# One gather a slot, two small copies on ScalarE, a reordered start of the last layer and a 32 by 32 block product in a four-layer attention kernel

## The chip, the cores and the metric

The kernel runs on one core of one Trainium2 chip. The metric is the device time of one execution in microseconds; less is better. Before the change, three runs took 1251.98, 1257.38 and 1260.51 us, median 1257.38 us.

## What is computed

The input x (8 batches of 256 rows, 256 wide) passes through four layers. Each adds a cross-attention and then a feed-forward part to x, after a row-wise normalisation. Layers 0, 2 and 3 have an attention of 16 heads of width 16 over 77 context keys (layer 1 has a small MLP over the context in its place); layers 1 and 2 end in a mixture of 8 experts, of which a row uses two (layer 1) or one (layer 2); layer 3 ends in an int8 product.

```python
def _L2_xattn_ref(q, k, v, W, b, mask):
    ...
    scores = jnp.einsum('bhqd,bhkd->bhqk', qh, kh) / jnp.sqrt(jnp.asarray(dh, q.dtype))
    ...
    attn = jax.nn.softmax(scores, axis=-1)
    out = jnp.einsum('bhqk,bhkd->bhqd', attn, vh)
    ...
    return out @ W.T + b
...
x = x + _L1_ffn_ref(_layernorm(x, axis=-1), L1_ffn_w_router, L1_ffn_w1, L1_ffn_w2, L1_ffn_w3)
x = x + _L2_xattn_ref(_layernorm(x, axis=-1), ctx_1024, ctx_1024, L2_xattn_W, L2_xattn_b, mask_BxS2_if0)
x = x + _L2_ffn_ref(_layernorm(x, axis=-1), ...)
x = x + _L3_xattn_ref(_layernorm(x, axis=-1), ctx_1024, ctx_1024, L3_xattn_Wq, L3_xattn_Wk, L3_xattn_Wv, L3_xattn_Wo)
```

## The kernel before

Each engine has its own written-out program; semaphores tie them together. Stages follow each other: setup, a0 (attention of layer 0), f0, m1, r1 (routing), e1 (experts of layer 1), a2 (attention of layer 2), r2, s2, e2 (experts of layer 2), a3 (attention of layer 3) and q3. The change touches the three attentions, `attention(stage)` in each engine's part. Stages a2 and a3 are fed by experts, so their attention first fetches the experts' rows back.

An attention works on 32 units: 8 batches, two groups of 8 heads, two tiles of 128 queries. It is a software pipeline over slots, four slots (`UNITS`) to a batch, and every engine executes its part of slot s in program order. For unit s:

- TensorE, `scores(s)` (L1349): four products, each with 32 rows of the array and a PSUM bank of its own. In a0 and a3 the queries of the next batch (L1301) come once in four slots, in a2 there are none.
- VectorE, `biased_scores(s)`: copy with bias (L951, in a3 L947), then the row maximum (L955).
- GpSimd (POOL): adds the negative maximum (L538). ScalarE: the exponential (L736), one slot later.
- VectorE, `reciprocal_sums(s-2)`: sum (L963) and reciprocal (L965), two slots later.
- GpSimd in the same slot: LB, a copy of the left-over keys (L523), and rsx, the reciprocals spread over the head width (L525).
- TensorE, `transposes(s-2)`, last in its slot: four transposes of the weights (L1358), one of LB (L1359), one of rsx (L1360), all into one pair of PSUM banks, for which the previous evacuation must be over. ScalarE evacuates them to PT (L750).
- TensorE, `values(s-3)`: the product with the left-over keys (L1370) and four with the first 128 of the 154 keys of a head pair (L1372). VectorE scales the outputs of two units at a time (L974).

Two heads share a row of 154 keys; 128 are transposed directly, and the other 26 are the left-over keys. Four head pairs give 4 times 26 = 104 left-over rows, which L1370 multiplies as one 128 by 128 product with a masked matrix VL.

Once a batch come the output projection (TensorE L1293), the residual sum (VectorE L873) with its row statistics (L880, L885), GpSimd's `deviations_and_shifts` (L473 to L484), ScalarE's normalisation (L695), four transposes of rows (L1271) and their evacuation (L702).

In a2 and a3 a batch's rows are also fetched: GpSimd starts indirect DMAs (L501), two per tile in a2 (four a batch), one per tile in a3 (two a batch), all in one slot, `gather_slot(b)` = 4b - 8, ahead of GpSimd's other work of that slot and into one buffer YG, so that it waits for `gathered_used` of the batch before. Two slots later VectorE adds them (L929 in a2, L932 in a3), with row statistics, deviations, normalisation and transposes behind.

Ahead of a3, TensorE makes keys (L1278), values (L1285) and, in `value_blocks(2, i)`, the rearranged values (L1314), which VectorE copies out of PSUM (L905, then L912 and L914); the attention's slots come after that. SP's queue loads the weights of layer 2's experts from the second batch's input transposes in a2 on.

Of the kernel before, what the change touches and what calls it, by code (L numbers as in the profile page):

```python
# [15 lines left out]
P = 128  # L16
# [51 lines left out]
def build(nc, a):  # L68
    with ExitStack() as ctx:
# [20 lines left out]
        LB = sb("LB", [P, 2, CHUNKS * LEFT])  # L90
# [33 lines left out]
        def carve(sizes, at=0):  # L124
            views = []
            for n in sizes:
# [34 lines left out]
        YG = dict(a2=WE[:, (E - 1) * EW:(E - 1) * EW + 2 * T * D].rearrange("p (t k d) -> p t k d", k=2, d=D),  # L161
                  a3=WE[:, EW:EW + T * D].rearrange("p (t k d) -> p t k d", k=1, d=D))
# [57 lines left out]
        gathered = sem("gathered"); gathered_used = sem("gathered_used")  # L220
# [39 lines left out]
        def gather_slot(b):  # L260

            return UNITS * b - 8
# [18 lines left out]
        def slots_of(stage):  # L281

            return range(gather_slot(0) if stage in FED_FROM else 0, transpose_slot(B - 1) + 1)
# [20 lines left out]
        GATHERED = dict(a2=0, a3=16 * TOPK["e1"] * NT)  # L304
# [162 lines left out]
        def _(pool):  # L467
# [27 lines left out]
            def gather(stage, b):  # L495

                fed = FED_FROM[stage]
                after(pool, gathered_used, FED[stage] + b if b else 0)
                for t in range(T):
                    for k in range(TOPK[fed]):  # L500
                        pool.indirect_dma_start(YG[stage][:, t, k], None, a[BUFS[fed][1]][:, :],  # L501
                                                bass.IndirectOffsetOnAxis(ap=slot_u[:, k, b * T + t:b * T + t + 1], axis=0)
                                                ).then_inc(gathered, 16)

            def attention(stage):
                layer, norms, shifts, order = LAYER[stage], NORM[stage], SHIFT[stage], ORDER[stage]
                u0 = NU * layer
                for s in slots_of(stage):
                    b, j = divmod(s, UNITS)
                    bg = batch_at(gather_slot, s)  # L510
                    if bg is not None and stage in FED_FROM:
                        gather(stage, bg)
# [4 lines left out]
                    if 2 <= s < NU + 2:  # L517
# [5 lines left out]
                        pool.tensor_copy(LB[:, q].rearrange("p (c i) -> p c i", i=LEFT), left)  # L523
# [10 lines left out]
                    if 0 <= s < NU:  # L534
# [3 lines left out]
                        pool.tensor_tensor(sc, sc, spread(mx[:, q], SK), ALU.add).then_inc(shifted, 1)  # L538

# [10 lines left out]
            pool.memset(leftrows[:, :], 0.0)  # L550
            pool.memset(XT[:, :, :, 0:1], 0.0)
            pool.iota(iota_i[:, :], pattern=[[1, SLOTS["e1"]]], base=0, channel_multiplier=0)
            for e in range(E):
# [14 lines left out]
                               pattern=[[-LEFT, CHUNKS], [0, 2]], channel_multiplier=1)  # L568
# [295 lines left out]
        def _(dve):  # L864
# [362 lines left out]
            for i in range(B // 2):  # L1227
                value_blocks(2, i)
# [36 lines left out]
        def _(pe):  # L1265
# [52 lines left out]
            def attention(stage):  # L1318
# [305 lines left out]
```

## Time and profile before

| what | us |
|---|---|
| runs: median (lowest to highest) | 1257.38 (1251.98 to 1260.51) |
| the profiled execution's own time | 1259.21 |
| its span, first to last instruction | 1257.5 |
| TensorE busy | 950.5 (76%) |
| VectorE busy | 580.4 (46%) |
| GpSimd busy | 417.5 (33%) |
| ScalarE busy | 399.7 (32%) |

The profile is of one execution. Busy shares are averages over stages with different limits: a0 lies at 45 to 182 us, a2 at 533 to 730 us, a3 at 995 to 1215 us. A row of the timeline gives start, duration, engine, line, operation, what was written and read, and in square brackets how long the engine had been idle before it and what ended that wait. PE is TensorE's matrix products, PEld its weight loads, DVE VectorE, ACT ScalarE, POOL GpSimd. The granted clock of TensorE (PEclk) is a share of 2.4 GHz: 1.00 is 2.4 GHz, 0.50 is 1.2 GHz, and between them lies a stretch with both.

### The profile page before, as it was taken

Reading aid. Unit: us, or ns where it says so; the run is one execution under the profiler, and the core shown is the slowest. Engines: PE = TensorE matmul, PEld = TensorE weight load, DVE = VectorE, ACT = ScalarE, POOL = GpSimd, SP = SyncE. Lnnn points to the kernel's source line nnn. Section 1 sums busy time; section 2 is a strip of 40 time slices with the busy share of each in tenths; the row PEclk is TensorE's granted clock in tenths of the full one; section 3 lists DMA queues with packets and bytes.
Section 4 is the critical chain, followed back from the end, with each engine's and each line's share of the span. In section 5 each row is a group of like instructions: output and inputs, shape, how many; then the busy total and the mean of one; then the engine's idle time right before and its main releaser. Section 6 shows DMA issues by size and latency. Waiting matters only on the chain. (4 is left out here: it accounts for less than half of the span.)

```text
span 1257.5 us, 17575 instructions
## 1 busy us (share of the span) xinstructions
PE 950.5 (76%) x4999; PEld 638.8 (51%) x5000; DVE 580.4 (46%) x1233; ACT 399.7 (32%) x740; POOL 417.5 (33%) x802
## 2 busy tenths in 40 slices
PE   7688849674279999817677759997999967777832
PEld 5466537541157777614455515664666644555520
DVE  4688726554132222246677632221121146666727
ACT  4355423221013332213344512221222224455510
POOL 5556635330740000056656502110000035544413
PEclk9799869976569999955767968998999977776865
DMA  5870010000221212138100020002111100000001
GB/s 160 284 252 1 1 43 4 2 7 1 92 72 59 66 60 65 61 102 319 34 17 18 1 101 26 25 17 63 51 42 47 44 17 12 15 9 10 1 0 67
DMA packets 60176, 71.16 MB, mean 57 GB/s; under 512 B 8171, under 2 KB 51923, under 8 KB 60115
## 3 DMA queue, kind: packets, MB, share of 16 engines
q1 hardware_dynamic: 55507, 57.81, 13.9%
q0 software_dynamic: 4608, 12.59, 3.0%
q8 instruction: 32, 0.52, 0.2%
q14 instruction: 29, 0.24, 0.1%
HBM read 45.73 MB, written 24.64 MB: 56 GB/s over the span
## 5 line engine op out<-in xcount | busy, mean ns | idle before, releaser
L1527 PE MATMUL PS<-WE,tmp 128*128 x496 | 184.5, 515 | 0.0
L1178 DVE TENSOR_TENSOR tmp<-PS,tmp 128x352 f32<-128x352 f32 (+1 forms) x78 | 47.4, 608 | 259.7 <-ACT tmp L837 259.7
L501 POOL DMA_INDIRECT WE<-ys,slot_u x48 | 47.2, 982 | 345.7 <-DMA ys<-tmp 333.8
L538 POOL TENSOR_TENSOR tmp<-tmp,small 128x616 f32<-128x616 f32 x96 | 116.7, 1216 | 113.5 <-DVE small L955 113.1
L750 ACT ACTIVATE tmp<-PS 128x768 f32<-128x768 f32 x96 | 77.9, 811 | 172.2 <-PE PS L1360 171.5
L1527 PEld LDWEIGHTS PS<-WE,tmp 128*128 128x128 f32 x496 | 91.0, 193 | 59.6 <-issue 35.3
L1358 PE MATMUL PS<-ident,tmp 128*128 128x128 f32 x384 | 73.8, 325 | 56.7 <-POOL rsx L525 56.3
L837 ACT ACTIVATE tmp<-PS 128x352 f32<-128x352 f32 (+1 forms) x78 | 41.4, 531 | 218.0 <-PE PS L1527 218.0
L1547 PE MATMUL PS<-WE,tmp 128*128 (+1 forms) x418 | 101.0, 380 | 2.1 <-DVE tmp L1190 2.1
L1271 PE MATMUL PS<-ident,XN 128*128 128x128 f32 x240 | 49.6, 343 | 68.1 <-ACT XN L695 54.1
L1358 PEld LDWEIGHTS PS<-ident,tmp 128*128 128x128 f32 x384 | 53.2, 166 | 76.1 <-POOL rsx L525 69.6
L1293 PE MATMUL PS<-W,tmp 128*128 128x256 f32 x320 | 87.0, 424 | 3.6 <-ACT XT L702 2.3
L630 POOL DMA_INDIRECT xs<-tmp,slot_u x48 | 46.6, 971 | 122.8 <-DVE tmp L1165 113.0
L1370 PE MATMUL PS<-tmp,VL 128*128 128x128 f32 x192 | 55.6, 378 | 38.3 <-ACT tmp L750 31.3
L955 DVE TENSOR_REDUCE small<-tmp 128x8 f32<-128x616 f32 x96 | 76.3, 795 | 10.0 <-issue 1.4
L1547 PEld LDWEIGHTS PS<-WE,tmp 128*128 128x128 f32 (+1 forms) x418 | 74.7, 190 | 10.9 <-issue 3.4
L963 DVE TENSOR_REDUCE small<-tmp 128x8 f32<-128x616 f32 x96 | 75.0, 781 | 6.3 <-issue 2.7
L1271 PEld LDWEIGHTS PS<-ident,XN 128*128 128x128 f32 x240 | 33.2, 173 | 86.9 <-issue 77.4
L1293 PEld LDWEIGHTS PS<-W,tmp 128*128 128x128 f32 x320 | 65.4, 212 | 19.5 <-issue 10.2
L736 ACT ACTIVATE tmp<-tmp 128x616 f32<-128x616 f32 x96 | 68.3, 712 | 20.7 <-POOL tmp L538 20.3
L695 ACT ACTIVATE XN<-X,SHIFTS,RSTDS 128x256 f32<-128x256 f32 x88 | 47.7, 592 | 72.9 <-POOL SHIFTS L484 72.9
L951 DVE TENSOR_TENSOR tmp<-PS,tmp 128x616 f32<-128x616 f32 x64 | 50.2, 785 | 40.2 <-PE PS L1349 40.2
(200 smaller groups left out, 1618.8 us busy)
## 6 DMA issues: line engine op xcount, KB each, us to landing
tmp<-xs SPq DMA_DIRECT2D x62, 128.0 KB, 2.0
ys<-tmp SPq DMA_DIRECT2D x62, 128.0 KB, 1.7
xs<-WE SPq DMA_DIRECT2D x4, 1536.0 KB, 9.5
WE<-in_L_w SPq DMA_DIRECT2D x16, 352.0 KB
WE<-in_L_rgT SPq DMA_DIRECT2D x8, 512.0 KB
WE<-in_L_ruT SPq DMA_DIRECT2D x8, 512.0 KB
WE<-in_L_rdT SPq DMA_DIRECT2D x8, 512.0 KB
X<-in_x SPq DMA_DIRECT2D x8, 256.0 KB, 6.9
```

Of the source, the lines that this page charges most:

```text
L538: pool.tensor_tensor(sc, sc, spread(mx[:, q], SK), ALU.add).then_inc(shifted, 1)
L736: act.activation(SC[:, k % 4], SC[:, k % 4], ACT.Exp, scale=FAR if stage == "a3" else 1.0).then_inc(exp_done, 1)
L750: act.activation(PT[:, u % 4], PT_PSUM, ACT.Copy).then_inc(pt_ready, 1)
L951: dve.tensor_tensor(sc.rearrange("p (c h k) -> p c h k", c=CHUNKS, k=SK), S_PSUM.rearrange("p c (h k) -> p c h k", k=SK), bias, ALU.add).t ...
L955: dve.tensor_reduce(mx[:, k % 2], sc.rearrange("p (h k) -> p h k", h=HG), AX.X, ALU.max, negate=True).then_inc(max_ready, 1)
L963: dve.tensor_reduce(sm[:, q], SC[:, k % 4].rearrange("p (h k) -> p h k", k=SK), AX.X, ALU.add)
L1271: last = pe.transpose(PS[:, BANK_X, g * S + t * P:g * S + (t + 1) * P], src[:, t, g * P:(g + 1) * P], ident[:, :])
L1293: last = pe.matmul(PS[:, bank, t * D:(t + 1) * D], left[:, c, t * P:(t + 1) * P], right[:, c], start=c == 0, stop=c == G - 1)
L1358: pe.transpose(PT_PSUM[:, c * P:(c + 1) * P], p[:, c * PAIR:c * PAIR + P], ident[:, :])
L1370: pe.matmul(PS[:, BANK_OT, cols], VL[:, b * G + g], p[:, CHUNKS * P:(CHUNKS + 1) * P], start=True, stop=False)
L1527: last = pe.matmul(PS[:, 2 * q + k, 0:F], XS[:, q, c], w, start=c == 0, stop=c == G - 1)
L1547: last = pe.matmul(PS[:, 6, 0:D], HT[0:n, q, c], w, start=c == 0, stop=c == chunks - 1)
```

## The change

Four things change.

- **One gather a slot.** The gathers of a batch start in slots 4b - 11 to 4b - 8, one a slot in a2 and one every second slot in a3, each at the end of GpSimd's slot, behind L538. YG has two buffers (in a2 the second lies in the unused query buffer), and a gather waits for the add of the batch before the last.
- **Small copies on ScalarE.** In a2 alone, ScalarE makes LB and rsx, behind its exponential and ahead of its evacuations.
- **The last layer's first rows early.** In a3, `value_blocks(2, i)` moves from ahead of the attention to its slot 0, on TensorE and VectorE, so that the adds, normalisations and transposes of the first batches come ahead of it.
- **Left-over keys in blocks.** LB becomes 128 wide, 32 columns for each head pair (26 used, 6 zero), and L1370's 128 by 128 product becomes four products of 32 rows by 32 columns on the diagonal of the array, all into one PSUM bank, each in its own 32 partitions. A memset of PSUM at each attention's start goes.

```diff
-        LB = sb("LB", [P, 2, CHUNKS * LEFT])
+        LB = sb("LB", [P, 2, P])
...
-        def gather_slot(b):
+        def gather_slot(b, t, k, K):
 
-            return UNITS * b - 8
+            return UNITS * b - 11 + t * 2 + k * (2 // K)
...
-            def gather(stage, b):
+            def gathers(stage, s):
 
                 fed = FED_FROM[stage]
-                after(pool, gathered_used, FED[stage] + b if b else 0)
-                for t in range(T):
-                    for k in range(TOPK[fed]):
-                        pool.indirect_dma_start(YG[stage][:, t, k], None, a[BUFS[fed][1]][:, :],
...
+                K = TOPK[fed]
+                for b in range(B):
+                    for t in range(T):
+                        for k in range(K):
+                            if gather_slot(b, t, k, K) == s:
+                                after(pool, gathered_used, FED[stage] + b - 1 if b >= 2 else 0)
+                                pool.indirect_dma_start(
+                                    YG[stage][b % 2][:, t, k], None, a[BUFS[fed][1]][:, :],
...
-                    if 2 <= s < NU + 2:
+                    if 2 <= s < NU + 2 and stage != "a2":
...
-                        pool.tensor_copy(LB[:, q].rearrange("p (c i) -> p c i", i=LEFT), left)
+                        pool.tensor_copy(LB[:, q].rearrange("p (c i) -> p c i", i=2 * DH)[:, :, 0:LEFT], left)
...
                         pool.tensor_tensor(sc, sc, spread(mx[:, q], SK), ALU.add).then_inc(shifted, 1)
+                    if stage in FED_FROM:
+                        gathers(stage, s)
...
+                    if 2 <= s < NU + 2 and stage == "a2":
+                        k = s - 2
+                        u, q = u0 + k, k % 2
+                        after(act, pt_psum, u - 1 if k >= 2 else 0)
+                        act.wait_ge(exp_done, u + 1)
+                        left = SC[:, k % 4].rearrange("p (c n) -> p c n", n=PAIR)[:, :, P:PAIR]
+                        act.activation(LB[:, q].rearrange("p (c i) -> p c i", i=2 * DH)[:, :, 0:LEFT], left, ACT.Copy)
+                        act.wait_ge(rsum_ready, u + 1)
+                        act.activation(rsx[:, q].rearrange("p (h d) -> p h d", d=DH), spread(rs[:, q], DH), ACT.Copy).then_inc(rsx_ready, 1)
...
-                dve.memset(PT_PSUM[3 * P // 4:P, CHUNKS * P:(CHUNKS + 1) * P], 0.0)
-                dve.drain()
                 for s in slots_of(stage):
+                    if s == 0 and stage == "a3":
+                        for i in range(B // 2):
+                            value_blocks(2, i)
...
-                    pe.transpose(PT_PSUM[0:n, CHUNKS * P:(CHUNKS + 1) * P], LB[:, k % 2], ident[:, :])
+                    pe.transpose(PT_PSUM[:, CHUNKS * P:(CHUNKS + 1) * P], LB[:, k % 2], ident[:, :])
...
-                    pe.matmul(PS[:, BANK_OT, cols], VL[:, b * G + g], p[:, CHUNKS * P:(CHUNKS + 1) * P], start=True, stop=False)
+                    for c in range(CHUNKS):
+                        at = slice(2 * DH * c, 2 * DH * (c + 1))
+                        pe.matmul(PS[at, BANK_OT, cols], VL[at, b * G + g, at], p[at, CHUNKS * P:(CHUNKS + 1) * P],
+                                  start=True, stop=False)
...
                 for s in slots_of(stage):
+                    if s == 0 and stage == "a3":
+                        for i in range(B // 2):
+                            pe.wait_ge(v_ready, B // 2 + i + 1)
+                            value_blocks(2, i)
                     if s == 0 and stage != "a2":
                         queries(0)
+                    if s == 0 and stage == "a3":
+                        pe.wait_ge(blocks_ready, 12)
...
-            for i in range(B // 2):
-                pe.wait_ge(v_ready, B // 2 + i + 1)
-                value_blocks(2, i)
-            pe.wait_ge(blocks_ready, 12)
             attention("a3")
```

## Rows read from the trace of the kernel before

**Rows 1.** Windows of a2: stretch, length, busy time of each engine, clock.

```profile
core 0: us, PE busy (x) PEld busy (x) DVE busy (x) ACT busy (x) POOL busy (x), PEclk, DMA share, GB/s
574.00:685.00 111.00, 83.85 (x564) 56.40 (x560) 76.20 (x150) 42.69 (x68) 71.81 (x132) 0.66 0.23 81
685.00:712.00 27.00, 20.65 (x205) 14.57 (x206) 23.13 (x45) 16.14 (x25) 17.91 (x36) 1.00 0.01 2
```

**Rows 2.** Waits of 574 to 685 us: waiter, releaser, total us, times, longest.

```profile
PE PS L1358 <- POOL rsx L525: 22.6, 8, 4.4
```

**Rows 3.** Timeline of GpSimd, first gather of a burst and the copy behind it.

```profile
640.85 1.04 POOL L501 DMA_INDIRECT WE<-ys,slot_u  x1 [0.15 <-issue]
...
645.87 0.29 POOL L525 COPY rsx<-small 128x128 f32<-128x128 f32 x1
```

**Rows 4.** Timeline of VectorE over one batch's four slots of a2.

```profile
648.66 0.80 DVE L951 TENSOR_TENSOR tmp<-PS,tmp 128x616 f32<-128x616 f32 x1 [4.12 <-PE PS L1349]
...
652.41 0.80 DVE L951 TENSOR_TENSOR tmp<-PS,tmp 128x616 f32<-128x616 f32 x1 [1.09 <-PE PS L1349]
...
666.40 0.20 DVE L965 RECIPROCAL small<-small 128x8 f32<-128x8 f32 x1
```

**Rows 5.** Timeline of TensorE's products in the slot behind that burst, a2.

```profile
646.22 1.12 PE L1358 MATMUL PS<-ident,tmp 128*128 128x128 f32 x4 [4.41 <-POOL rsx L525]
...
648.66 0.80 PE L1370 MATMUL PS<-tmp,VL 128*128 128x128 f32 x2
649.39 0.66 PE L1372 MATMUL PS<-tmp,WE 128*32 128x128 f32 x8
649.98 1.12 PE L1358 MATMUL PS<-ident,tmp 128*128 128x128 f32 x4
```

**Rows 6.** Timeline of TensorE's products in one slot of a0.

```profile
127.80 0.60 PE L1358 MATMUL PS<-ident,tmp 128*128 128x128 f32 x4
...
129.52 0.49 PE L1370 MATMUL PS<-tmp,VL 128*128 128x128 f32 x2 [0.43 <-ACT tmp L750]
129.94 0.43 PE L1372 MATMUL PS<-tmp,WE 128*32 128x128 f32 x8
130.78 0.65 PE L1358 MATMUL PS<-ident,tmp 128*128 128x128 f32 x4 [0.42 <-POOL rsx L525]
```

**Rows 7.** Timeline of TensorE: output projections of two batches of a2.

```profile
657.80 1.99 PE L1293 MATMUL PS<-W,tmp 128*128 128x256 f32 x8
...
680.40 3.44 PE L1293 MATMUL PS<-W,tmp 128*128 128x256 f32 x8
```

**Rows 8.** Groups by line, ScalarE: count, busy us, mean ns, idle before.

```profile
L736 ACT ACTIVATE tmp<-tmp 128x616 f32<-128x616 f32 x96 | 68.3, 712 | 20.7 <-POOL tmp L538 20.3
...
L695 ACT ACTIVATE XN<-X,SHIFTS,RSTDS 128x256 f32<-128x256 f32 x88 | 47.7, 592 | 72.9 <-POOL SHIFTS L484 72.9
...
L846 ACT ACTIVATE tmp<-PS 96x128 f32<-96x128 f32 x39 | 10.6, 272 | 0.0
```

**Rows 9.** Timeline, start of a2: a gather, the add behind it, first maxima.

```profile
548.64 0.95 POOL L501 DMA_INDIRECT WE<-ys,slot_u  x1 [0.30 <-issue]
551.46 1.83 DVE L929 SCALAR_TENSOR_TENSOR X<-WE,gate,X 128x256 f32<-128x256 f32 x4 [8.58 <-DMA WE<-ys,slot_u]
...
561.18 2.39 POOL L538 TENSOR_TENSOR tmp<-tmp,small 128x616 f32<-128x616 f32 x2
```

**Rows 10.** Timeline, start of a3: last value copy, first add, queries, scores.

```profile
1006.67 0.69 DVE L905 COPY WE<-PS 77x512 f32<-77x512 f32 x1 [1.04 <-PE PS L1285]
...
1015.55 0.76 DVE L932 TENSOR_TENSOR X<-X,WE 128x256 f32<-128x256 f32 x2 [0.15 <-issue]
...
1022.40 3.75 PE L1301 MATMUL PS<-XT,W 128*128 128x256 f32 x8 [0.78 <-ACT XT L702]
...
1029.05 0.90 PE L1349 MATMUL PS<-KBD,tmp 32*128 32x154 f32 x8 [2.90 <-ACT tmp L715]
```

**Rows 11.** Waits of 1066 to 1157 us, in a3.

```profile
PE PS L1358 <- POOL rsx L525: 9.6, 7, 2.1
```

More of the change, by code:

```diff
@@ L160, in build @@
         XR, YO, XD = (f.rearrange("p (u d) -> p u d", d=D) for f in (XRf, YOf, XDf))
-        YG = dict(a2=WE[:, (E - 1) * EW:(E - 1) * EW + 2 * T * D].rearrange("p (t k d) -> p t k d", k=2, d=D),
-                  a3=WE[:, EW:EW + T * D].rearrange("p (t k d) -> p t k d", k=1, d=D))
+        YG = dict(a2=(WE[:, (E - 1) * EW:(E - 1) * EW + 2 * T * D], QTf[:, 0:2 * T * D]),
+                  a3=(WE[:, EW:EW + T * D], WE[:, EW + T * D:EW + 2 * T * D]))
+        YG = {stage: [f.rearrange("p (t k d) -> p t k d", t=T, d=D) for f in pair] for stage, pair in YG.items()}
         shared_w = [W[:, 2 * k:2 * k + 2].rearrange("p a g d -> p (a g d)") for k in range(2)]
@@ L219, in build @@
         xt2_psum = sem("xt2_psum")
-        gathered = sem("gathered"); gathered_used = sem("gathered_used")
+        gathered = [sem(f"gathered{i}") for i in range(2)]; gathered_used = sem("gathered_used")
         tri_ready = sem("tri_ready")
@@ L281, in slots_of @@
         def slots_of(stage):
-            return range(gather_slot(0) if stage in FED_FROM else 0, transpose_slot(B - 1) + 1)
+            return range(gather_slot(0, 0, 0, 1) if stage in FED_FROM else 0, transpose_slot(B - 1) + 1)
         def norm_order(stage):
@@ L509, in attention @@
                     b, j = divmod(s, UNITS)
-                    bg = batch_at(gather_slot, s)
-                    if bg is not None and stage in FED_FROM:
-                        gather(stage, bg)
                     bi = batch_at(in_deviations_slot, s)
@@ L550, in _ @@
             pool.memset(leftrows[:, :], 0.0)
+            pool.memset(LB[:, :, :], 0.0)
             pool.memset(XT[:, :, :, 0:1], 0.0)
@@ L576, in _ @@
                                pattern=[[DH, HG]], channel_multiplier=-1)
-            pool.affine_select(out=left_pairs, in_=left_pairs, compare_op=ALU.is_ge, fill=0.0, base=LEFT - 1,
-                               pattern=[[LEFT, CHUNKS], [0, 2]], channel_multiplier=-1)
+            pool.affine_select(out=left_pairs, in_=left_pairs, compare_op=ALU.is_ge, fill=0.0, base=2 * DH - 1,
+                               pattern=[[2 * DH, CHUNKS], [0, 2]], channel_multiplier=-1)
             pool.affine_select(out=firstrows[:, :], in_=firstrows[:, :], compare_op=ALU.not_equal, fill=1.0, base=SK,
@@ L920, in add_gathered @@
                 K = TOPK[FED_FROM[stage]]
-                dve.wait_ge(gathered, GATHERED[stage] + 16 * K * T * (b + 1))
+                dve.wait_ge(gathered[b % 2], GATHERED[stage] + 16 * K * T * (b // 2 + 1))
                 dve.drain()
@@ L926, in add_gathered @@
                     for t in range(T):
-                        x, y = X[:, b * T + t], YG[stage][:, t, k]
+                        x, y = X[:, b * T + t], YG[stage][b % 2][:, t, k]
                         if stage == "a2":
@@ L1575, in _ @@
             pe.wait_ge(kt_ready, 2 * G)
-            for i in range(B // 2):
-                pe.wait_ge(v_ready, B // 2 + i + 1)
-                value_blocks(2, i)
-            pe.wait_ge(blocks_ready, 12)
             attention("a3")
```

14 lines of the change are left out of this document (7 added, 7 removed).

## The prediction

> **What bounds the kernel now.** I read the windows by stage first, then the waits inside the slow stretch, then the timeline of each engine there.
>
> The windows of a2 hold the main finding. From 574 to 685 us, while gathers are issued, five batches take 111 us, 22.2 us each; from 685 to 712 us, with no gather left, two batches take 27 us, 13.5 us each [rows 1]. No engine is full in the slow stretch: TensorE is busy 84 of 111 us, at a mean clock of 0.66, VectorE 76, GpSimd 72. So engines wait for each other in turn. In the fast stretch the clock is 1.00.
>
> The waits of the slow stretch name the place: TensorE stood 22.6 us before its transposes, waiting for GpSimd's rsx, in waits of up to 4.4 us [rows 2]. The timeline shows why. GpSimd's burst of four gathers begins at 640.85, and rsx, queued behind it, begins at 645.87: 5.0 us for the burst and the short left copy, some 1.25 us a gather [rows 3]. TensorE's transposes start at 646.22 after 4.41 us of idling [rows 5]; the next scores follow them, so VectorE stands 4.12 us too [rows 4]. And the transposes behind the stall take 1.12 us, against 0.60 to 0.65 in a0 [rows 5, 6], which is about the ratio of the two clock levels, 1.2 and 2.4 GHz: the stall also puts TensorE on the lower one.
>
> What would set the pace without the burst is in VectorE's rows. From 648.66 to the end of the reciprocal at 666.60 it does one batch's work in 17.94 us, of which 1.09 us is a wait for scores [rows 4]: 16.85 us of own work.
>
> **The change part by part.** The sum is made against the profiled execution's own 1259.2 us (span 1257.5); it lies 1.8 us above the median of 1257.4.
>
> *Gathers in a2, steady part.* The same four gathers remain, 1.25 us each, but each stands at the end of its slot, behind L538; the next piece in GpSimd's queue is mostly the next slot's L538, which needs a maximum that VectorE makes a slot later. GpSimd was busy 72 us of 111, 14.4 a batch [rows 1], and loses two copies a unit, so it has room. They land two slots ahead of the add, some 8 us. SP's expert weights, whose start hangs on the second batch's input transposes, move up with the stage and still share the queues with the first gathers; the two slots cover that, and what a late landing would cost is a wait ahead of the add on VectorE, part of the slow end below.
>
> So the stall goes, and three loops remain, each per batch:
>
> - VectorE: 16.85 us, as above.
> - TensorE with the evacuation: from one set of transposes to the point where the next could start, 130.78 less 0.42 of waiting less 127.80 = 2.56 us at the high clock [rows 6] and 649.98 - 646.22 = 3.76 us at the low one [rows 5]. Four of them, an output projection of 1.99 or 3.44 us [rows 7] and two sets of row transposes, priced as the L1358 rows of the same form at 0.65 or 1.12: 13.5 us or 20.7 us.
> - ScalarE with TensorE, which is new: the copies of unit k stand behind the exponential of unit k+1 and ahead of the transposes of k. From transposes to PT ready 1.72 us [rows 6] or 2.44 us [rows 5], the exponential 0.71, and two copies. ScalarE has no such copy in the trace; the nearest row is 96 by 128 at 0.27 [rows 8], and GpSimd's rsx copy takes 0.29 [rows 3]. I take 0.27 each. That is 2.97 or 3.69 a slot; four slots and four normalisations of 0.59 [rows 8] make 14.3 or 17.1 us.
>
> At the high clock VectorE is the longest and hides the other two. I take 17.9 us, VectorE's work and one wait of the size still seen for scores (1.09). Ends: 16.85 (no wait left), 20.7 (TensorE at the low clock throughout). Gain: 5 times (22.2 - 17.9) = 21.5 us, between 7.5 and 26.8.
>
> *a2's last two batches* run at 13.5 us. ScalarE's loop, with two normalisations, is 13.1 there, so the moved copies cost nothing by it, hidden behind VectorE; uncovered they would cost 8 times 0.27, 2 us. I take 0.
>
> *a2's start.* The second batch's add begins at 551.46, 1.87 us after its last gather's issue ended at 549.59 [rows 9]. With two buffers, two of its four gathers go right behind the first four and two remain behind the first batch's deviations: 2 times 1.25 = 2.5 us earlier. L538's first pair at 561.18, now behind a third burst, gains a little more. I take 3, between 2.5 and 4.5.
>
> *a3's start.* The first add stands at 1015.55, though VectorE ended its last value copy at 1007.36 [rows 10]; in between lie the value blocks, 8.2 us. The add moves to about 1007.9, behind the cast alone, 7.7 us earlier, and with it the first rows' transposes, which put the queries at 1014.7. But now the value blocks stand ahead of the queries. They can start when the row transposes end, 0.78 us ahead of that (the queries' own wait for XT) [rows 10], and last the same 8.2 us, so the queries start near 1022.1 and not at 1022.40. What is won besides: the scores start 2.90 us after the queries end (1026.15), because ScalarE takes the second batch's normalisation first; that is over by then, and I leave 0.8 for the queries' evacuation, an estimate a little above the 0.71 of the exponential [rows 8]. Together 0.3 + 2.1 = 2.4 us, between 0 (VectorE comes late to the blocks, because the second add is now ahead of them) and 7.7.
>
> *a3's gathers.* The waits for rsx come to 9.6 us there, in seven waits [rows 11]. One of two gathers still stands just ahead of rsx in a slot where TensorE waits, the other moves to a slot where TensorE is at the queries. I take 3 us, between 0 and 5 times 1.25 = 6.
>
> *Left-over blocks.* From the left-over product to the next four products it is 0.42 us at the high clock [rows 6] and 0.73 at the low one [rows 5]. Eight instructions of 32 by 32 are not in the trace; nearest are the eight of 128 by 32 (L1372), four products in separate columns, which take 0.59 to the next start at the low clock [rows 5] and 0.42 at the high one (129.94 to 130.36) [rows 6]. By these the change is 0 at the high clock and -0.14 at the low. In a0 (high clock) I take 0, in a3 half of its 32 units at the low one, 2 us; in a2 it hides behind VectorE. From below, blocks that run wholly inside the following products save up to 0.42 a unit over a0's and a3's 64 units, 27 us; from above, blocks that run one after the other cost as much as four left-over products, 1.68 us in place of 0.42. I take the L1372 rows because both split the array into pieces with output partitions of their own.
>
> Against that the Trainium skill, in "TensorEngine Tiling (Array Packing)", section "Gotcha 1: PSUM Pressure", says that different row tiles cannot use one PSUM bank at the same time. The scores give each row tile a bank of its own and the products of L1372 share one row tile, so no run here shows four row tiles in one bank; by that rule the sum would take the upper price, and the time would be the third rival's.
>
> The wider LB transposes and the memset that goes are under 0.2 us a stage.
>
> Sum: 21.5 + 0 + 3 + 2.4 + 3 + 2 = 31.9 us; 1259.2 - 31.9 = **1227 us**.
>
> **The rivals.**
>
> *TensorE stays at the low clock in a2.* It is busy 84 of 111 us now; with shorter waits it should leave the low clock, as from 685 us on. If waits behind the adds still put it there, its loop of 20.7 us is the bound: 5 times 2.8 us more, 1241 us.
>
> *A wait in the place of the removed one.* rsx of unit k now waits for the exponential of k+1, hence for GpSimd's L538, some 1.2 us each [rows 9]. Should the maxima come late, ScalarE's low-clock loop grows by L538 in each slot: 17.1 + 4 times 1.2 = 21.9, and a2's steady part gains nothing: 1248 us. Against it: VectorE's order gives most maxima more than a slot's lead. It decides from a loop of about 20 us on.
>
> *The blocks run one after the other.* Then 1.26 us more a unit in a0, 40 us; in a3, half the units at the low clock, where four products of 0.73 cost 2.19 more, 55 us; and none of the 2 gained: about 1324 us, slower. It decides from some 0.5 us a unit, where 32 us over 64 units are used up. For it: four row tiles in one bank, unseen here. Against it: L1372's four share a bank without a queue.
>
> *Everything overlaps.* The blocks flow into the next products, half of 0.42 saved over 64 units, 13 us, and a2 runs at 16.85 us, 5 us more: 1209 us.
>
> **How the numbers follow.** Forecast 0.50 (1218 to 1238: 17.0 to 19.0 us a batch in a2 is 4.5 us less or 5.5 more, and 5 us either way for the small terms), low clock 0.20, replaced wait 0.12, blocks in sequence 0.08, everything overlapping 0.10. A measurement of this kernel can tell about 1% from no change, so faster means below 1245. That holds for the forecast, the overlapping case and 0.17 of the low clock's 0.20: 0.77. Within 1%: the replaced wait and the rest of the low clock, 0.15. Slower: 0.08. The range leaves out the blocks in sequence and the far ends: 1207, the overlapping case less 2, to 1248, the replaced wait.
>
> **What would show it.** In the profile after: in a2, no two gathers in a row on GpSimd between L538s, no wait of 4 us of TensorE for rsx, five batches of about 18 us, VectorE busy over 85% of them, the clock above 0.85; ScalarE's copies near 0.27. L1370's eight instructions should reach L1372 within 0.45 us at the high clock. a3's first scores should come 2 to 3 us sooner after the last expert. It is wrong if transposes in a2 wait as long as before, for ScalarE now, if a batch with gathers takes over 20 us, or if a slot of a0 grows by more than 0.2 us.

## The result and the profile after

The changed kernel takes 1209.07 us, median of 4 runs (1206.34 to 1210.15), against 1254.68 us of the kernel before in the same comparison: a ratio of 0.9629, 95% interval 0.9584 to 0.9675. In a second comparison it took 1210.10 us, ratio 0.9648 (0.9617 to 0.9678). The forecast was 1227 with a range of 1207 to 1248: the direction and the range hold, the forecast itself is 18 us too high, and the time is that of the rival in which everything overlaps (1209).

The profiled execution after took 1210.15 us (span 1208.4), 49.1 us of span less than the one before. Most lines of the listing moved by 2 to 16: L538 is L540 now, L501 is L505, L525 is L527 (GpSimd) and L750 (ScalarE, a2), L1358 is L1371, L1370 is L1385, L1372 is L1388, L1301 is L1314, L1314 (value blocks) is L1327.

The windows of the kernel after, in the columns of [rows 1]: a0 from the first to the last of GpSimd's maxima adds, a2 with gathers, a2's last two batches, a3 from its fourth to its last unit.

```profile
47.00:156.20 109.20, 91.12 (x1013) 62.08 (x1011) 89.14 (x166) 58.18 (x92) 69.41 (x130) 0.96 0.38 130
565.40:648.60 83.20, 64.79 (x684) 41.02 (x684) 74.83 (x151) 51.87 (x108) 60.74 (x89) 0.89 0.34 120
648.60:676.10 27.50, 21.10 (x230) 13.46 (x230) 22.32 (x44) 17.92 (x39) 14.98 (x21) 0.88 0.00 1
1012.60:1143.60 131.00, 105.83 (x992) 70.56 (x991) 99.41 (x192) 78.53 (x126) 71.75 (x148) 0.84 0.04 10
```

Five batches of a2 with gathers take 83.2 us, 16.65 each, where they took 110.4 (22.07 each; 22.2 by the round window of [rows 1]). VectorE is busy 74.8 of 83.2 us, 90%, and the clock is 0.89 where it was 0.66.

GpSimd's timeline in a2, and the waits of that window, which answer to [rows 3] and [rows 2]:

```profile
598.49 1.22 POOL L540 TENSOR_TENSOR tmp<-tmp,small 128x616 f32<-128x616 f32 x1
599.86 1.04 POOL L505 DMA_INDIRECT tmp<-ys,slot_u  x1 [0.15 <-issue]
601.63 1.21 POOL L540 TENSOR_TENSOR tmp<-tmp,small 128x616 f32<-128x616 f32 x1 [0.73 <-DVE small L969]
603.00 0.97 POOL L505 DMA_INDIRECT tmp<-ys,slot_u  x1 [0.16 <-issue]
```

```profile
PE PS L1371 <- ACT rsx L750: 10.0, 15, 1.1
...
DVE tmp L965 <- PE PS L1362: 1.5, 2, 1.2
```

Each gather lies in a gap between two of GpSimd's maxima adds. TensorE's longest wait for rsx is 1.1 us where it was 4.4. VectorE waits for scores twice in five batches, 1.5 us in all. In the kernel before, over the same window as [rows 2], that wait was:

```profile
DVE tmp L951 <- PE PS L1349: 26.7, 11, 4.5
```

So about 25 of the 27 us that these batches gained are VectorE's waits for scores.

The left-over blocks at the high clock (a0) and at the low one (a3), which answer to [rows 6] and [rows 5]:

```profile
127.45 0.27 PE L1372 MATMUL PS<-ident,LB 128*128 128x128 f32 x1
127.56 0.27 PE L1373 MATMUL PS<-ident,rsx 128*128 128x128 f32 x1
...
128.74 0.42 PE L1385 MATMUL PS<-tmp,VL 32*32 32x128 f32 x8 [0.43 <-ACT tmp L764]
129.09 0.42 PE L1388 MATMUL PS<-tmp,WE 128*32 128x128 f32 x8
...
1032.77 0.65 PE L1385 MATMUL PS<-tmp,VL 32*32 32x128 f32 x8
1033.35 0.66 PE L1388 MATMUL PS<-tmp,WE 128*32 128x128 f32 x8
```

From the first block to the next products it is 0.35 us (128.74 to 129.09), where the single product took 0.42; at the low clock 0.58, where it took 0.73. All 32 units of a0 show 0.35 or 0.58.

The start of a3, which answers to [rows 10]:

```profile
980.15 1.09 PE L1284 MATMUL PS<-ident,XN 128*128 128x128 f32 x4 [6.14 <-ACT XN L700]
981.03 1.92 PE L1327 MATMUL PS<-WE,firstrows 77*128 77x256 f32 x4
982.74 1.91 PE L1327 MATMUL PS<-WE,leftrows 77*128 77x256 f32 x4
...
994.69 2.92 PE L1314 MATMUL PS<-XT,W 128*128 128x256 f32 x8
998.38 0.54 PE L1362 MATMUL PS<-KBD,tmp 32*128 32x154 f32 x8 [0.78 <-ACT tmp L720]
```

TensorE stands 6.14 us for the first rows and then does the value blocks at the low clock, 1.71 us apart; the queries start 13.66 us behind the first of them.

Where the 49.1 us went, from the start times of VectorE's scores (L951 and L965 in a2) and of the first gathers in both traces:

| stretch | before | after | gain | in the sum |
|---|---|---|---|---|
| a0, first to last unit | 110.9 | 109.2 | 1.7 | 0 |
| a0's last unit to a2's first gather | 377.2 | 374.5 | 2.7 | 0 |
| a2, first gather to fourth unit | 37.8 | 34.5 | 3.2 | 3 |
| a2, five batches with gathers | 110.4 | 83.2 | 27.1 | 21.5 |
| a2, last two batches | 28.4 | 29.5 | -1.1 | 0 |
| a3, first gather to fourth unit | 44.9 | 45.5 | -0.6 | 2.4 |
| a3, fourth to last unit | 147.4 | 131.0 | 16.4 | 5 |
| the rest | | | -0.3 | 0 |

### The profile page after: what moved, and what is told of

Same layout as the page of the kernel before. It is cut to its first block and busy times, and to the rows that moved or that the text cites. A ratio compares the mean times of both kernels' runs of the same rounds, so it can differ in the third digit from the quotient of the medians.

```text
span 1208.4 us, 18723 instructions
## 1 busy us (share of the span) xinstructions
PE 919.9 (76%) x5575; PEld 607.7 (50%) x5576; DVE 578.3 (48%) x1230; ACT 412.9 (34%) x804; POOL 403.8 (33%) x739
## 5 line engine op out<-in xcount | busy, mean ns | idle before, releaser
L540 POOL TENSOR_TENSOR tmp<-tmp,small 128x616 f32<-128x616 f32 x96 | 116.5, 1214 | 107.3 <-DVE small L969 104.0
L505 POOL DMA_INDIRECT WE<-ys,slot_u x32 | 32.5, 1016 | 341.2 <-DMA ys<-tmp 335.3
L1371 PE MATMUL PS<-ident,tmp 128*128 128x128 f32 x384 | 69.6, 311 | 40.1 <-POOL rsx L527 21.8
L1306 PE MATMUL PS<-W,tmp 128*128 128x256 f32 x320 | 81.9, 405 | 3.5 <-ACT XT L707 2.3
L1371 PEld LDWEIGHTS PS<-ident,tmp 128*128 128x128 f32 x384 | 49.5, 157 | 58.7 <-POOL rsx L527 30.5
L1284 PEld LDWEIGHTS PS<-ident,XN 128*128 128x128 f32 x240 | 33.1, 172 | 86.3 <-issue 76.7
L1385 PE MATMUL PS<-tmp,VL 32*32 32x128 f32 x768 | 45.5, 312 | 40.5 <-ACT tmp L764 36.1
L1306 PEld LDWEIGHTS PS<-W,tmp 128*128 128x128 f32 x320 | 62.1, 201 | 17.7 <-issue 9.5
L846 ACT ACTIVATE tmp<-PS 128x256 f32<-128x256 f32 x62 | 23.8, 383 | 125.1 <-PE PS L1537 125.1
```

What stands on the lines that cost most here:

```text
L1284: last = pe.transpose(PS[:, BANK_X, g * S + t * P:g * S + (t + 1) * P], src[:, t, g * P:(g + 1) * P], ident[:, :])
L1306: last = pe.matmul(PS[:, bank, t * D:(t + 1) * D], left[:, c, t * P:(t + 1) * P], right[:, c], start=c == 0, stop=c == G - 1)
L1371: pe.transpose(PT_PSUM[:, c * P:(c + 1) * P], p[:, c * PAIR:c * PAIR + P], ident[:, :])
L1385: pe.matmul(PS[at, BANK_OT, cols], VL[at, b * G + g, at], p[at, CHUNKS * P:(CHUNKS + 1) * P], start=True, stop=False)
```

## The experiments

Each kernel is the kernel before or the changed kernel with the edit shown. The table has every run: medians, ratios to the kernel before in the same comparison, and two stretches of the table above from the profiled execution.

| kernel | us | ratio (95%) | a2, five batches | a3, fourth to last unit |
|---|---|---|---|---|
| before | 1254 to 1257 | 1 | 110.4 | 147.4 |
| before, gathers alone (e5) | 1217.04 | 0.9711 (0.9685 to 0.9737) | 87.5 | 135.5 |
| before, ScalarE's copies alone (e6) | 1243.47 | 0.9913 (0.9886 to 0.9941) | 96.5 | 145.0 |
| changed | 1209.07 | 0.9629 (0.9584 to 0.9675) | 83.2 | 131.0 |
| changed, again (e13) | 1210.10 | 0.9648 (0.9617 to 0.9678) | 83.2 | 131.1 |
| changed, bursts (e1) | 1239.33 | 0.9866 (0.9841 to 0.9892) | 98.2 | 143.8 |
| changed, GpSimd's copies (e2) | 1212.71 | 0.9666 (0.9641 to 0.9692) | 88.0 | 133.9 |
| changed, one left-over product (e3) | 1219.13 | 0.9694 (0.9668 to 0.9720) | 83.8 | 137.2 |
| changed, value blocks first (e4) | 1205.73 | 0.9600 (0.9577 to 0.9624) | 84.2 | 129.2 |
| changed, blocks twice (e8) | 1203.84 | 0.9586 (0.9557 to 0.9614) | 82.6 | 126.6 |
| e4, add moved (e10) | 1214.13 | 0.9667 (0.9639 to 0.9696) | 84.5 | 143.2 |
| e4, sums early (e11) | 1205.86 | 0.9621 (0.9589 to 0.9653) | 83.2 | 133.4 |
| e11, blocks twice (e12) | 1195.45 | 0.9552 (0.9521 to 0.9582) | 82.7 | 123.3 |
| e12, a0 with one set (e14) | 1193.64 | 0.9528 (0.9503 to 0.9553) | 82.8 | 123.3 |

The changed kernel's two profiled executions agree within 0.1 us in both stretches, so a stretch tells more than a median does; between them a2's last two batches differ, though (29.5 and 28.4 us), so the 1.1 us lost there in the table of gains is no cost of the change. A profile is still one execution: those of e4 and e10 took 2.4 and 5.0 us more than the medians of their kernels.

**The gathers undone (e1).** In the changed kernel the gathers go back to a burst with one buffer. This takes back the placing and the second buffer together; no run separates them. In the kernel before, though, no gather of a2 waited for the buffer: behind the first gather, GpSimd's idle time ahead of one is at most 0.3 us, and none of it ends with VectorE's add.

```diff
-            return UNITS * b - 11 + t * 2 + k * (2 // K)
+            return UNITS * b - 8
...
-                                after(pool, gathered_used, FED[stage] + b - 1 if b >= 2 else 0)
+                after(pool, gathered_used, FED[stage] + b if b else 0)
...
+                    if bg is not None and stage in FED_FROM:
+                        gather(stage, bg)
...
-                    if stage in FED_FROM:
-                        gathers(stage, s)
```

> The changed kernel (1209.07 us) with one part undone: the gathers of a batch are issued together at the head of one slot into one buffer again, as in the kernel before; ScalarE's copies, the 32 by 32 blocks and the moved value blocks stay. Theory A (the placing of the gathers carries most of the gain): in a2 the burst of 5.0 us no longer holds rsx, which is ScalarE's now, but it holds the maxima's add on GpSimd, and the exponential and rsx behind that, so a batch with gathers goes from 16.65 us back to 20 or more (5 batches, 17 us or more); a2's start loses 3.7 us; and in a3 the two gathers ahead of rsx bring back the waits that keep the queries at the low clock (3.15 in place of 2.00 us), about 1 to 2 us a batch, 5 to 10 us. Together 1235 to 1245. Rival B (taking the copies off GpSimd was enough): a2 stays at about 17 us a batch, only the two starts and a3 lose: 1215 to 1220.

It took 1239.33 us, 29 to 30 us more than the changed kernel, a time within theory A. GpSimd's timeline, the windows of a2 and a3, and a3's rows on TensorE:

```profile
610.33 1.04 POOL L501 DMA_INDIRECT WE<-ys,slot_u  x1 [0.16 <-issue]
...
614.19 0.95 POOL L501 DMA_INDIRECT WE<-ys,slot_u  x1 [0.30 <-issue]
615.16 1.22 POOL L538 TENSOR_TENSOR tmp<-tmp,small 128x616 f32<-128x616 f32 x1
```

```profile
569.00:667.00 98.00, 73.22 (x686) 46.95 (x684) 75.94 (x150) 51.08 (x108) 61.60 (x91) 0.78 0.28 98
1030.00:1173.90 143.90, 113.47 (x993) 74.79 (x992) 99.85 (x192) 78.23 (x126) 72.23 (x150) 0.79 0.03 10
```

```profile
L1367 PE MATMUL PS<-ident,tmp 128*128 128x128 f32 x113 | 22.2, 329 | 21.2 <-POOL rsx L525 21.2
L1310 PE MATMUL PS<-XT,W 128*128 128x256 f32 x48 | 19.7, 582 | 0.0
```

In a2 the burst, 4.8 us from 610.33 to 615.16, now stands ahead of the maxima's add, and a batch is back at 19.6 us, a little under theory A's 20. In a3, which has no copy on ScalarE, the stretch grows by 12.8 us, more than its 5 to 10. Here are the two lines that answer to these in the changed kernel:

```profile
L1371 PE MATMUL PS<-ident,tmp 128*128 128x128 f32 x112 | 21.7, 327 | 14.6 <-POOL rsx L527 14.6
...
L1314 PE MATMUL PS<-XT,W 128*128 128x256 f32 x48 | 13.8, 435 | 0.0
```

The waits for rsx grow by 6.6 us (14.6 to 21.2) and the queries, which are the same products in the same number, by 5.9 us (13.8 to 19.7): the mean instruction takes 582 ns in place of 435, as more of them run at the low clock. Together 12.5 of the 12.8. In the kernel before these queries were dearer still, which two lines of its own trace of a3 show:

```profile
L1358 PE MATMUL PS<-ident,tmp 128*128 128x128 f32 x112 | 22.6, 338 | 19.8 <-POOL rsx L525 19.7
L1301 PE MATMUL PS<-XT,W 128*128 128x256 f32 x48 | 21.6, 628 | 0.0
```

**ScalarE's copies undone (e2).**

```diff
-                    if 2 <= s < NU + 2 and stage != "a2":
+                    if 2 <= s < NU + 2:
...
-                        act.activation(LB[:, q].rearrange("p (c i) -> p c i", i=2 * DH)[:, :, 0:LEFT], left, ACT.Copy)
-                        act.wait_ge(rsum_ready, u + 1)
-                        act.activation(rsx[:, q].rearrange("p (h d) -> p h d", d=DH), spread(rs[:, q], DH), ACT.Copy).then_inc(rsx_ready, 1)
```

> The changed kernel (1209.07 us) with GpSimd making the left copy and rsx in a2 again, as in the kernel before; the rest stays. Theory A (one gather a slot is enough): rsx waits behind one gather of 1.0 us at most, VectorE stays without a gap at 16.65 us a batch: within 2 us of the changed kernel, 1207 to 1212. Rival B (both parts are needed): each slot of a2 has a gather ahead of the left copy and rsx, TensorE's transposes wait about 1 us in each, and a batch goes to 19 or 20 us: 5 times 2.5 to 3.5, 1221 to 1227.

1212.71 us, just outside theory A. The five batches take 88.0 us in place of 83.2, 17.6 each, and TensorE's longest wait for rsx is 2.4 us and not 1.1:

```profile
PE PS L1362 <- POOL rsx L527: 12.2, 13, 2.4
```

Neither theory's price is right: the copies are worth 1 us a batch behind spread gathers. In the total, with intervals that overlap, it can't be told from nothing.

**One left-over product (e3).**

```diff
-                    for c in range(CHUNKS):
-                        at = slice(2 * DH * c, 2 * DH * (c + 1))
-                        pe.matmul(PS[at, BANK_OT, cols], VL[at, b * G + g, at], ...
+                    pe.matmul(PS[:, BANK_OT, cols], VL[:, b * G + g], ...
```

> The changed kernel (1209.07 us) with the left-over keys as one 128 by 128 product a unit again (with the 104 columns of the left copy and the memset that go with it). Reading of the traces: the blocks take 0.35 us to the next product at the high clock and 0.58 at the low one, the single product 0.42 and 0.72. Theory A: 0.07 to 0.14 us a unit, in a0 and a3 alone, 64 units, plus what the shorter stretch does to the clock in a0's last output projection (2 us): 1214 to 1220, a0 3 to 4 us longer, a2 unchanged. Rival B (a3's gain of 16.4 us is the blocks'): a3 10 us or more longer, 1223 to 1230. Rival C (worth nothing, as forecast for a0): 1209 to 1211.

1219.13 us, 9 to 10 more: theory A's time, at its upper end, though a0 grows less than the 3 to 4 us that it had. The single product's stretch is back at 0.42 us in a0:

```profile
129.21 0.49 PE L1384 MATMUL PS<-tmp,VL 128*128 128x128 f32 x2 [0.42 <-ACT tmp L763]
129.63 0.43 PE L1386 MATMUL PS<-tmp,WE 128*32 128x128 f32 x8
```

a0 is 1.4 us longer (32 times 0.07 is 2.2), a2's five batches 0.5, a3 6.1. In a3 the mean stretch goes from 0.435 to 0.526 us, 32 times 0.09, 2.9 us; the clock there is 0.81 in place of 0.84, and the rest of the 6.1 goes with it. That the one causes the other was not tried apart.

**The value blocks first again (e4).**

```diff
-                    if s == 0 and stage == "a3":
-                        for i in range(B // 2):
-                            value_blocks(2, i)
...
+            for i in range(B // 2):
+                value_blocks(2, i)
...
             attention("a3")
```

> The changed kernel (1209.07 us) with the value blocks of the last layer ahead of its first rows again. The forecast gave the move 2.4 us: 1211.5 by that. In the traces a3's first scores stand 36.31 us behind the last expert's copy and not 34.36, because the value blocks now run at the low clock (1.91 us a group and not 1.03): by this reading the kernel without the move is 1 to 2 us faster, 1207 to 1208, and the first scores stand 34 to 35 us behind the last expert's copy. The times alone can hardly tell these; the trace from the last expert to the first scores does.

1205.73 us, 3.3 to 4.4 less than the changed kernel, and 1 to 2 below what was expected; the intervals overlap, so the trace decides. TensorE's timeline:

```profile
975.43 1.03 PE L1326 MATMUL PS<-WE,firstrows 77*128 77x256 f32 x4
...
981.48 1.03 PE L1326 MATMUL PS<-WE,leftrows 77*128 77x256 f32 x4
989.25 1.09 PE L1283 MATMUL PS<-ident,XN 128*128 128x128 f32 x4 [6.75 <-ACT XN L700]
991.12 3.75 PE L1313 MATMUL PS<-XT,W 128*128 128x256 f32 x8 [0.78 <-ACT XT L707]
996.29 0.54 PE L1361 MATMUL PS<-KBD,tmp 32*128 32x154 f32 x8 [1.43 <-ACT tmp L720]
```

The value blocks follow the last keys at the high clock, 0.86 us apart, while the first rows are on their way; the scores start 29.6 us behind the first gather and not 33.1 (33.3 in e13). By the fourth unit 1.7 of the 3.5 us are left. The move was a loss at a3's start.

**Gathers alone, and copies alone, in the kernel before (e5, e6).** The edits are the first two parts of the change, as shown in the diff ahead of the prediction, each by itself.

> The kernel before (1256.7 us) with one part of the change alone: one gather a slot into two buffers, in a2 and a3. Theory A (the placing carries the gain by itself): a2's batches go from 22.07 us to some 17.7, as in the changed kernel with GpSimd's copies (17.5 to 18.2), a2's start gains 3.5 us and a3 10 to 13 us: 5 times 4.4 + 3.5 + 10 to 13 less, 1218 to 1221. Rival B (it needs ScalarE's copies or the blocks beside it): rsx still waits behind a gather in each slot while TensorE is at the low clock, a batch stays at 19 to 20 us and a3 gains under 5: 1236 to 1243.

> The kernel before (1256.7 us) with one part of the change alone: in a2 ScalarE makes the left copy and rsx in place of GpSimd; the gathers stay in bursts of four with one buffer. Theory A (the burst then holds the maxima's add on GpSimd in place of rsx): a batch at 19.7 us in place of 22.07, as in the changed kernel with bursts: 5 times 2.4, 1243 to 1247, a0 and a3 unchanged. Rival B (the wait of rsx was the whole of it): a batch at 17 us, 5 times 5, 1230 to 1233. Rival C (nothing, as the same burst stands in the same chain): 1255 to 1258.

e5 took 1217.04 us, 37 less than before, 1 us beyond theory A's span; e6 1243.47, 10 less, which is theory A. The windows of the five batches, of e5 and of e6:

```profile
565.80:653.40 87.60, 69.03 (x560) 46.56 (x559) 76.50 (x151) 42.69 (x67) 70.37 (x129) 0.85 0.33 116
```

```profile
571.70:668.20 96.50, 73.60 (x550) 50.16 (x549) 76.13 (x150) 50.98 (x107) 61.83 (x91) 0.78 0.29 100
```

The gathers carry four fifths of the whole gain by themselves. With the other parts as each was taken out of the changed kernel it adds up: 37 for the gathers, 3 to 4 for the copies (e2), 9 to 10 for the blocks (e3), less 3 to 4 for the first rows (e4), 44 to 47, where 44 to 46 us were seen in the two comparisons. The parts were not put in one after the other, and they are not independent: the copies are worth 10 us beside the bursts (e6) and 3 to 4 behind spread gathers.

**The blocks twice (e8).** Each unit's set is issued twice, the second over the first.

```diff
-                    for c in range(CHUNKS):
+                    for n, c in enumerate(2 * list(range(CHUNKS))):
...
-                                  start=True, stop=False)
+                                  start=True, stop=n < CHUNKS)
```

> The changed kernel (1209.07 us) with the four 32 by 32 blocks of each unit issued twice, the second set over the first, so that what one set costs is seen in the time to the next products. Theory A (the four row tiles work at the same time in the one bank): a set adds about what a single product takes behind another, 0.2 to 0.35 us a unit at the high clock and up to 0.6 at the low one; over a0's and a3's 64 units 15 to 30 us with the clock, 1222 to 1240, and the stretch from the first block to the next products grows from 0.35 to at most 0.7 us. Rival B (they queue in the bank, and the 0.35 us seen hides it in the products behind): four more single products a unit, 0.8 to 1.6 us, 50 us or more: from 1260 on, and the stretch grows to 1.2 us or more.

Neither: 1203.84 us, 5 to 6 less than the changed kernel, with an interval that meets that of its first comparison and not that of its second. On the price of a set theory A is right:

```profile
128.33 0.64 PE L1385 MATMUL PS<-tmp,VL 32*32 32x128 f32 x16 [0.43 <-ACT tmp L764]
128.90 0.43 PE L1388 MATMUL PS<-tmp,WE 128*32 128x128 f32 x8
```

The stretch is 0.57 us: the second set adds 0.22. A pass over 128 columns takes 0.11 us here (L1372 to L1373 in the changed kernel's rows, 127.45 to 127.56), and each block is two instructions, so by estimate one block alone is 0.22 and four in a row would be 0.88. In e8's trace the four instructions of one pass also start within 0.02 us of the first, and the next pass 0.11 to 0.13 us behind. The four row tiles work at the same time in the one bank. Where the theory failed is the time. Windows of a0 and a3:

```profile
48.50:160.90 112.40, 96.92 (x1245) 68.29 (x1242) 89.55 (x166) 58.09 (x92) 69.39 (x130) 0.97 0.37 127
1014.00:1140.70 126.70, 99.41 (x1219) 69.14 (x1218) 99.57 (x193) 78.03 (x126) 71.81 (x149) 0.96 0.04 11
```

a0, at the high clock anyway (0.96 and 0.97), grows by 3.2 us. a3 shrinks by 4.4 us with 8 more instructions in each unit, at a clock of 0.96 in place of 0.84: what the higher clock gives there is more than the second set takes.

**The add moved behind the sums in a3 (e10).** From e4; `taken` holds the add, its statistics and the row maximum; the deviations and the normalisation follow on GpSimd and ScalarE.

```diff
+                def taken(s):
+
+                    b = batch_at(add_slot, s)
+                    if b is not None and stage in FED_FROM:
+                        add_gathered(stage, b)
+                        row_stats(norms + order["in", b], b)
...
-                    b = batch_at(add_slot, s)
-                    if b is not None and stage in FED_FROM:
-                        add_gathered(stage, b)
-                        row_stats(norms + order["in", b], b)
...
+                    taken(s if stage == "a2" else s - 1)
```

> The changed kernel with the value blocks back ahead of the last layer's first rows (1205.7 us), and in a3 the add of the gathered rows, its statistics and the row maximum moved on VectorE by less than a slot, behind the next unit's sum and maximum (on GpSimd and ScalarE the deviations and the normalisation follow). In a3's trace TensorE still stands 2.1 us a batch for rsx, whose sum waits behind this work on VectorE although the exponential ended 4.8 us earlier. Theory A (this order sets a3's batch now): 1 to 2.3 us a batch less over seven batches, 1190 to 1199. Rival B (VectorE's and ScalarE's chain behind the queries sets it, and the wait of TensorE only moves to another slot): within 2 us of 1205.7. Rival C (the first rows' transposes come late now and hold TensorE): slower, 1208 to 1215.

1214.13 us, rival C. One slot of TensorE, and its waits in a3:

```profile
1055.17 0.43 PE L1403 MATMUL PS<-tmp,WE 128*32 128x128 f32 x8
1059.15 1.08 PE L1299 MATMUL PS<-ident,XN 128*128 128x128 f32 x4 [3.56 <-ACT XN L703]
...
1063.58 2.94 PE L1329 MATMUL PS<-XT,W 128*128 128x256 f32 x8
```

```profile
L1386 PE MATMUL PS<-ident,tmp 128*128 128x128 f32 x109 | 20.5, 320 | 1.8 <-POOL rsx L527 1.8
...
L1299 PE MATMUL PS<-ident,XN 128*128 128x128 f32 x48 | 9.9, 342 | 23.5 <-ACT XN L703 23.5
```

In e4 the first of the two lines is:

```profile
L1370 PE MATMUL PS<-ident,tmp 128*128 128x128 f32 x113 | 21.2, 318 | 16.9 <-POOL rsx L527 16.9
```

The wait for rsx is almost gone (1.8 us where e4 has 16.9), and 23.5 us of waits for the normalised rows stand in its place.

**The sums early (e11), and the blocks twice on top (e12, e14).** From e4; in a3 VectorE makes the next unit's sum ahead of the add, the add keeps its slot, and GpSimd makes rsx ahead of the deviations. e12 adds e8's edit to it, e14 takes that back in a0.

```diff
+                    if sooner(s):
+                        reciprocal_sums(s - 1)
                     b = batch_at(add_slot, s)
```

> The changed kernel once more, on the same chip as the two beside it, so that small differences can be read against it: 1206 to 1211.

> The changed kernel with the value blocks back ahead of the last layer's first rows (1205.7 us), and in a3 only the sum of the next unit moved on VectorE: ahead of the add of the gathered rows, where its exponential has long ended; GpSimd makes rsx ahead of the deviations. The add and its statistics keep their slot, so the row transposes, which held TensorE 3.6 us a batch where the add itself was moved, move by under 1 us. Theory A (the order of VectorE's work ahead of rsx sets a3's batch): TensorE's waits for rsx, 16.9 us in a3, go to under 5, and with TensorE waiting less its clock there rises above 0.88: 1 to 2 us a batch, seven batches, 1192 to 1199. Rival B (VectorE's own work and the queries' chain set it): under 0.5 us a batch, 1202 to 1206. Rival C (the wait moves to the row transposes again): 1208 or more.

> The same kernel as the one with the early sums, with the four blocks of each unit issued twice. Where the set was doubled in the changed kernel, a0 grew by 3.2 us, 0.1 us a unit, and a3 shrank by 4.4, at a granted clock of 0.96 in place of 0.84. Theory A (the second set is worth what it does to the clock): another 2 to 6 us less than the kernel beside it, a3 at a clock above 0.95, a0 3 us longer. Rival B (the gain of the doubling was the run's chance or goes with the wait for rsx): 0 to 7 us more than the kernel beside it.

> The kernel with the early sums and the doubled blocks (1195.45 us, ratio 0.9552), with a0 back at one set of blocks a unit; a2 and a3 keep two. Theory A (the second set pays where TensorE waits often enough to fall to the low clock, as in a3, and costs 0.1 us a unit where it keeps the high one anyway, as in a0): a0 is 2 to 3 us shorter, a3 as it was (123 us from its fourth to its last unit, clock 0.96): 1192 to 1194, ratio 0.952 to 0.954. Rival B (the clock of a0's end carries on into the stages behind it, or the gain was chance): 1195 to 1199.

The changed kernel again took 1210.10 us, e11 1205.86, e12 1195.45, e14 1193.64. e11's time lies in rival B's span, and neither sign of theory A came; its stretch of a3 is 133.4 us, longer than e4's 129.2:

```profile
L1319 PE MATMUL PS<-XT,W 128*128 128x256 f32 x48 | 20.6, 603 | 0.0
L1376 PE MATMUL PS<-ident,tmp 128*128 128x128 f32 x108 | 19.6, 311 | 9.2 <-POOL rsx L527 9.1
```

The waits for rsx fell to 9.1 us, about half of e4's 16.9 and not below 5, and most queries went back to the low clock (603 ns where e4 has 435, at a mean clock of 0.84 where e4 has 0.88): what the order won, the clock took. With the second set the same order takes 123.3 us at a clock of 0.96. Windows of a3, e12 and then e14:

```profile
1005.00:1128.30 123.30, 97.06 (x1207) 68.02 (x1200) 96.07 (x193) 78.22 (x126) 73.05 (x150) 0.96 0.04 11
```

```profile
1012.00:1135.00 123.00, 96.62 (x1197) 67.87 (x1196) 94.99 (x194) 75.20 (x120) 71.07 (x150) 0.96 0.03 10
```

e12 is 10.4 us below e11, more than expected. e14's a3 is the same and its a0 1.2 us shorter, less than the 2 to 3 expected; e12 and e14 can't be told apart in the total. Both are faster than the changed kernel, e14 by 1.0 to 1.2% (0.9528 against 0.9629 and 0.9648).

## Why the prediction was right in sign and short in size

**a2, steady part: right place, right new bound, term 5.6 us short.** The burst was the stall: alone out of the way it gives 37 us (e5), alone put back it costs 30 (e1). VectorE is the bound that takes its place, as argued, and the loops of TensorE and of ScalarE with it stay hidden. The step that failed is the choice of 17.9: I kept the 1.09 us wait for scores, seen in a batch that follows a stall, in a batch without one. At a clock of 0.89 it is nearly gone (1.5 us in five batches), and the end 16.85 holds (16.65 measured). The rivals of the low clock and of the replaced wait fell.

**a2's start and last batches** came as said: 3.2 us for 3, and no loss in the second execution.

**a3's steady part: the step that failed most, 16.4 for 5.** The gathers there were priced by the waits for rsx alone, 9.6 us of them; the window of [rows 11] is 91 of the stretch's 147 us, and the whole has 19.8. Their price has a second half that stood in no wait: in the kernel before, TensorE is at the low clock for most of the queries, and six batches of them run 628 ns an instruction in place of 435. The traces show it: waits 19.8 to 14.6 and queries 21.6 to 13.8 make 13 of the 16.4 us, and e1 brings both back; the gathers alone (e5) take 11.9 us off the stretch. A wait of 2.1 us once a batch stands in both kernels; what went are 2.6 us of the first wait and the shorter ones behind (1.8, 0.4 and 0.8 us). Five of the six batches of queries are at the high clock now although that wait of 2.1 us is still ahead of them, and what makes the difference stays open. The left-over product is the rest: 32 times the difference of the mean stretches, 0.533 to 0.435, 3.1 us; taking the blocks out again (e3) costs 6.1 us there, the clock with it.

**The blocks: the bound was right, the point taken too high.** I took the time of L1372's products, 0 saved at the high clock and 0.14 at the low one. Measured are 0.07 and 0.15, nearer to that than to half of 0.42. The low-clock price was almost exact. Over the whole kernel the blocks are worth 9 to 10 us (e3) for 2 in the sum. In a0 itself little of that is seen: its units gained 1.7 us, but the kernels with the single product (before, e3, e5, e6) have 109.5 to 110.9 us there and those with one set of blocks 107.6 to 109.9. An output projection at a0's end took 1.8 us to the next products after the change and 3.6 before; it is not the blocks' doing, for e3 and e5, which have the single product, show 1.8 too.

Against the blocks stood the rule of the Trainium skill, "TensorEngine Tiling (Array Packing)", section "Gotcha 1: PSUM Pressure", that different row tiles cannot use one PSUM bank at the same time. The trace does not agree for this case: four row tiles, each with its own 32 partitions of the bank, finish in two passes of 0.11 us, the estimate for one alone (0.22 us a set, e8). The rival built on it, about 1324 us, fell.

**a3's start: wrong in sign.** The sum had 2.4 us; the stretch is 0.6 us longer, and undoing the move gains 1.7 there and 3.5 to the first scores (e4). The step that failed is the price of the value blocks in their new place: I took VectorE's 8.2 us for them. Moved behind the wait for the first rows they run at TensorE's low clock, 13.66 us, and TensorE sets the pace. The clock of the place that work is moved to was not looked at; [rows 10] had it, in the queries of 3.75 us behind that same wait.

**The chances.** The overlapping case, at 0.10, came true by its time and by a2's 16.65 us a batch, but not by its other half, 13 us for the blocks: there it was mainly a3's clock that filled the place, so that the time agrees is in part luck. The rival's 1209 also adds the blocks' 13 us to a sum that holds 2 for them already; in place of them they give 1211. a0 and a3 were priced at the clock of the kernel before.

Of the signs named ahead, single gathers between GpSimd's adds, no wait of 4 us for rsx, VectorE over 85% (90%), a clock above 0.85 (0.89) and eight blocks within 0.45 us (0.35) all came; five batches of 18 us came shorter, ScalarE's copies take 0.28 and 0.30 us, and a3's first scores stand 33.1 us behind its first gather where it was 31.3: later, not sooner.

## What to carry to other kernels

A queued instruction that costs 1 us where nobody waits costs 5 when four of them stand ahead of a link of the chain: put each behind the last thing that its engine owes in a slot. The second buffer lets it start ahead of the previous batch's add; what it is worth by itself was not run. When a stall goes, price the work behind it again at the higher clock, and when work is moved behind a wait, at the lower one: here the waits themselves were only about half of what the stalls in a3 cost. And look at the clock before taking more waits out of a stage: e11's order took almost half of TensorE's waits for rsx out of a3 and gained nothing that can be measured, until the second set of blocks came with it.

## What the runs showed of the hardware

- Four 32 by 32 products on the diagonal, all into one PSUM bank in separate partitions, work at the same time: a second set adds 0.22 us at the high clock (e8), two passes of 0.11, where four in a row would be eight passes.
- Redundant products can make a stage faster. A second set in each unit took a3 from 131.0 to 126.6 us at a clock of 0.84 and then 0.96, and with the early sums from 133.4 to 123.3; in a0, already at 0.96, it cost 3.2 us. What makes the chip grant the clock is not settled by these runs.
